# One more head's recency factor on GpSimd, and the projection one step later, in an audio tower kernel

## The edit

Head 6 joins the heads whose factor GpSimd applies, and its correction product on TensorE goes. On GpSimd, head 0's multiplication comes ahead of the maxima's parts, the sum of both averages moves ahead of head 6's multiplication, and the deviation of inputs moves from step 1 to step 2. On TensorE, `project` moves from step 6 to step 7. ScalarE's copy of the projected row (`h2_out`) moves from behind the last exponential of an iteration to behind the first of the next.

```diff
-BY_POOL = 2
+BY_POOL = (0, 1, 4, 5, 6)
@@ gpsimd: iteration
                 for h in range(NH):
+                    if h == 6 and begins_group(scan) and scan.group > 0:
+                        both_averages(scan.group)
+                    if i.exists and h in BY_POOL:
+                        near(i, h)
                     if h == 0 and nxt.exists:
                         max_parts(nxt)
-                    if i.exists and h % HG < BY_POOL:
-                        near(i, h)
                     if h == 1 and done.exists:
                         deviation(done)
-                    if h == 1 and begins_group(ahead) and ahead.group > 0:
+                    if h == 2 and begins_group(ahead) and ahead.group > 0:
                         deviation_of_inputs(ahead.group)
...
-                    if h == 6 and begins_group(scan) and scan.group > 0:
-                        both_averages(scan.group)
@@ scalar: iteration
                     if i.exists:
                         exps(i, h)
+                    if h == 0 and done.exists:
+                        h2_out(done)
...
-                    if h == 7 and old.exists:
-                        h2_out(old)
...
             run_pipeline(iteration)
+            h2_out(end[0])
@@ tensor: scores_t
-                if h % HG < BY_POOL:
+                if h in BY_POOL:
                     last.then_inc(s_st, 1)
                     return
@@ tensor: weigh
-                pe.wait_ge(s_near, row.count(2 * BY_POOL, BY_POOL * (g + 1)))
+                pe.wait_ge(s_near, row.count(len(BY_POOL), sum(h < HG * (g + 1) for h in BY_POOL)))
@@ tensor: iteration
-                    if h == 6 and old.exists:
-                        project(old)
                     if h == 6 and begins:
                         turn_rstd(ahead.group, nxt if nxt.exists else None)
+                    if h == 7 and old.exists:
+                        project(old)
```

## The computation

```python
attn = jnp.einsum('bhqd,bhkd->bhqk', q, k) / math.sqrt(hd)
pos = jnp.arange(seq_len)[None, :] - jnp.arange(seq_len)[:, None]
bias = jnp.where(pos <= 0, pos.astype(jnp.float32) * math.log(0.9), 0.0)
attn = jax.nn.softmax(attn + bias[None, None, :, :], axis=-1)
out = jnp.einsum('bhqk,bhkd->bqhd', attn, v).reshape(batch, seq_len, hidden)
return jnp.einsum('bsh,oh->bso', out, w_out) + b_out
h = h + attention(layernorm(h))          # then: h = h + ffn(layernorm(h))
```

## Where the time went without the edit

| | before |
|---|---|
| median of 3 runs | 989.68 us (989.24 to 989.74) |
| profiled execution: time / span of the core | 989.52 us / 987.7 us |
| granted TensorE clock, mean | 1.0 |
| busy: TensorE, its weight loads | 951.9 us (96%), 770.2 us (78%) |
| busy: VectorE, ScalarE, GpSimd | 830.4 us (84%), 741.0 us (75%), 467.8 us (47%) |
| chain that ended last | TensorE 89%, VectorE 3%, queue of SyncE 3%, DMA 2% |
| 310 to 360 us alone: TensorE, VectorE, ScalarE, GpSimd busy of 50 us | 50.00, 43.75, 41.36, 35.58 us |

### Profiler output for the unedited kernel

How to read it: one execution, slowest core, us unless ns; L and a number is a source line. 1 busy time by engine, 2 the same in 40 slices (tenths; PEclk the granted TensorE clock), 3 DMA queues, 4 the chain that set the end, 5 groups by cost and what they waited for, 6 DMA issues and landing times.

```text
span 987.7 us, 28194 instructions
## 1 busy us (share of the span) xinstructions
PE 951.9 (96%) x9216; PEld 770.2 (78%) x9216; DVE 830.4 (84%) x1710; ACT 741.0 (75%) x1838; POOL 467.8 (47%) x886
## 2 busy tenths in 40 slices
PE   3799999999999999999999999999999999999997
PEld 2577777777778777777778766788888888888886
DVE  5788888889888988988888884788889888888886
ACT  2278887888888888888888877767777767777774
POOL 4357767777767776776777645239200000000000
PEclk9999999999999999999999999999999999999999
DMA  2322322322323323323223220111111111111111
GB/s 55 93 66 78 94 70 79 97 73 75 95 76 80 91 80 92 80 76 93 77 73 94 69 55 18 43 45 51 44 46 50 45 48 48 48 49 47 50 47 40
DMA packets 115002, 64.94 MB, mean 66 GB/s; under 512 B 74638, under 2 KB 113814, under 8 KB 114866
## 3 DMA queue, kind: packets, MB, share of 16 engines
q1 hardware_dynamic: 114145, 62.94, 23.6%
q10 hardware_dynamic: 720, 0.20, 0.1%
HBM read 15.36 MB, written 16.38 MB: 32 GB/s over the span
## 4 chain that ended last, share of the span: by engine, by line
PE 89%; DVE 3%; SPq 3%; DMA 2%; issue 1%; ACT 1%; DVEq 0%; ACTq 0%
PE ps_st L1317 12%; PE ps_o L1342 12%; PE ps_s L1290 11%; PE ps_st L1534 8%; PE ps_qk L1550 8%; PE ps_s L1534 8%; PE ps_in L1550 8%; PE ps_tail L1376 3%; PE ps_st L1325 3%; PE ps_tail L1355 3%; PE ps_tail L1561 2%; PE ps_tail L1242 2%; SPq L409 1%; PE ps_qk L1242 1%; PE ps_qk L1255 1%
## 5 line engine op out<-in xcount | busy, mean ns | idle before, releaser
L920 DVE TENSOR_REDUCE mx<-ps_s 125x2 f32<-125x500 f32 x512 | 338.3, 670 | 67.2 <-PE ps_s L1290 64.7
L713 ACT ACTIVATE pt<-ps_st 125x500 f32<-125x500 f32 x512 | 305.4, 597 | 85.9 <-PE ps_st L1325 77.0
L1317 PE MATMUL ps_st<-stacks 100*125 100x250 bf16 x1024 | 204.4, 281 | 1.1 <-ACT pt L713 1.1
L1290 PE MATMUL ps_s<-stacks 96*125 96x250 bf16 x1024 | 199.7, 277 | 5.3 <-DVE mx L920 4.0
L608 POOL TENSOR_TENSOR pt<-pt,factor 125x250 f32<-125x250 f32 x256 | 167.6, 672 | 27.4 <-ACT pt L713 27.4
L1136 DVE TENSOR_TENSOR stacks<-stacks 128x1000 bf16<-128x1000 f32 x128 | 154.0, 1203 | 4.4
L1317 PEld LDWEIGHTS ps_st<-stacks 100*125 100x125 bf16 x1024 | 113.9, 137 | 33.9 <-ACT pt L713 21.4
L1290 PEld LDWEIGHTS ps_s<-stacks 96*125 96x125 bf16 x1024 | 124.5, 140 | 18.9 <-issue 11.4
L1342 PE MATMUL ps_o<-pt,v_sb 125*17 125x250 f32 x2048 | 133.7, 378 | 0.0
L783 ACT ACTIVATE stacks<-ps_st,b_sel 128x250 f32<-128x250 f32 x256 | 99.1, 471 | 38.5 <-PE ps_st L1534 38.5
L1134 DVE CAST stacks<-stacks 128x1000 bf16<-128x1000 f32 x128 | 86.9, 679 | 43.3 <-PE ps_qk L1550 24.5
(11 more groups left out here) (211 smaller groups left out, 1556.1 us busy)
## 6 DMA issues: line engine op xcount, KB each, us to landing
stacks<-parts SPq DMA_DIRECT2D x384, 62.5 KB, 2.5
h_rows<-h_all SPq DMA_DIRECT2D x64, 125.0 KB
stacks<-h_rows SPq DMA_DIRECT2D x64, 125.0 KB
out_h<-stacks SPq DMA_DIRECT2D x64, 125.0 KB
wf<-in_w SPq DMA_DIRECT2D x16, 256.0 KB, 3.7
xq_rows<-xq SPq DMA_DIRECT2D x48, 62.5 KB
xe_rows<-xe SPq DMA_DIRECT2D x48, 62.5 KB, 2.5
x_raw<-in_x SPq DMA_DIRECT2D x16, 125.0 KB, 3.2
```

The source lines that it names most:

```text
L713: act.activation(pt[0:P, h, :, :].rearrange("p a t -> p (a t)"), ps_st[h % 2][0:P, 0:NT * T], ACT.Exp, scale=LAMBDA).then_inc(s_exp, 1)
L920: dve.tensor_reduce(mx[0:P, row.u % 2, h * NT:(h + 1) * NT], ps_s[h % 2][0:P, 0:NT * T].rearrange("p (a t) -> p a t", a=NT), AX_X, ALU.max ...
L1290: last = pe.matmul(ps_s[h % 2][0:P, t * T:(t + 1) * T], head(0, row, h, ROWS_MAX, t * P, P), head(1, row, h, ROWS_MAX, 0, T), start=True, ...
L1317: last = pe.matmul(ps_st[h % 2][0:P, t * T:(t + 1) * T], head(1, row, h, ROWS_ALL, t * P, P), head(0, row, h, ROWS_ALL, 0, T), start=(t == ...
```

## Measured

Run time went down by 0.61%.

| | before | after |
|---|---|---|
| median of 4 runs each | 989.46 us (989.24 to 989.74) | 983.41 us (982.45 to 984.26) |
| ratio of the times | | 0.9939 (0.9928 to 0.9951) |
| profiled execution: time / span of the core | 989.52 us / 987.7 us | 983.04 us / 981.3 us |
| busy: TensorE, VectorE, ScalarE, GpSimd | 951.9, 830.4, 741.0, 467.8 us | 939.3, 830.3, 745.4, 506.0 us |

The kernel is 6.05 us faster.

A forecast was written before the change was run, and what follows sets the result against it. The prediction took TensorE to bound the attention stage: 989.7 - 7.0 us for the product, with nothing sure beyond it, is 982.7 us. It forecast 982.5 us, range 976.5 to 988 us.

The forecast's parts named there:

- TensorE bounds the stage: Attention stage: ScalarE's exponentials spend 85.9 us waiting, nearly all on TensorE's score products; TensorE's own row is almost without gaps.
- 64 x 0.11 us, all of it on the path: TensorE, attention stage: one correction product fewer in each of 64 rows, 0.11 us each, gains 7.0 us.
- GpSimd should fit: GpSimd, attention rows: one more multiplication of 0.67 us a row fits; maxima's parts near 314.8 us, TensorE's turn about 315.2 us.
- the projection's move would gain 0 to 6 us and lose 2 at most: TensorE, behind head 7's scores: 0.6 us of products cover VectorE's and ScalarE's lag; gain 0 to 6 us, loss at most 2.
- the danger at the rows with the weight split and at the turn of the maxima: GpSimd falls behind; the turn waits 0.4 us in 32 rows, scan-side work 0.2 us in 64: 992 to 1,008 us; slower 0.11.

## Looking back

### Why the prediction was right, and where its reasons were not

**The main cause.** The larger part of the gain is head 6's correction product, gone from the order of TensorE, which bounds the attention stage: 4.4 of some 6 us, once GpSimd's new order makes room for it. GpSimd's new order alone took 988.2 us (ratio to the kernel before 0.9985), 1.5 us; with head 6 on GpSimd as well 984.35 us (0.9941), so the product is worth 0.0044 or 4.4 us; with the projection's move as well, the whole change, 983.41 us (0.9939), 0.2 us more, which is inside the intervals. Taken in another sequence the shares are others: GpSimd's order and the projection's move, with the product left on TensorE, took 986.54 us (0.9963), so the move is worth 2.2 us ahead of the product and the product 2.4 us on top of it. The two overlap, since the move brings a wait that swallows the product's time in one row of four. The product alone does not do it: head 6 on GpSimd in the old order took 996.37 us, 0.66% slower than before.

**That TensorE bounds the stage** was right. Wherever a row's time (from one turn of the maxima on TensorE to the next) became longer or shorter and the reason was looked for, it was a product or a wait in TensorE's order; and ScalarE and VectorE, whose busy time stayed the same within 5 us, mostly waited for it.

**The sum "64 x 0.11 us, all of it on the path"** is the step that was mis-sized: 7.0 us were forecast for the product, and 4.4 us or 2.4 us came of it. A product does hold TensorE for 0.11 us, by the starts of its neighbours, not the 274 ns of its row. But it pays in full only where TensorE doesn't wait later in the same row. With the projection in its old place its removal gained 0.08 us in each kind of row, since the projection's second group of products, which needs ScalarE's copy of the turned heads, then started 0.14 us behind the first in place of 0.11 us; that is 4.4 us in all. In the final order, giving the product back to TensorE took 986.54 us, so there it was worth 2.4 us: 0.11 us in two rows of four, 0.02 us in the third, and nothing in the fourth, where a wait followed. That the forecast of 982.5 us came within a microsecond was luck in this: 1.5 us of GpSimd's order, which it had not counted, filled much of the gap.

**"GpSimd should fit"** was right, with little to spare: in the fullest rows the maxima's parts end 0.26 us before TensorE turns them, where the prediction had put 0.4 us. The prediction looked for the danger at the rows with the weight split and at the turn of the maxima. It was elsewhere. With head 6's multiplication ahead of the sum of both averages, GpSimd waits for head 6's exponential with the sum behind it, and TensorE's product that spreads the sum waits too: 0.71 us in one row of every four. The change avoids just that, by putting the sum first; with this move, and the inputs' deviation one step later, head 6 on GpSimd took 986.91 us in place of 996.37 us.

**That the projection's move would gain 0 to 6 us and lose 2 at most** held for the net, 0.2 us (2.2 us with the product still on TensorE), but the prediction missed that it would do both at once. In two rows of four it gave 0.12 to 0.22 us; that this is the other engines' lag, as thought, fits the timeline but was not tested by itself. In one row of four it took away what had covered ScalarE's copy of `rs_wide`, the token stage's reciprocal deviations: the turn of that copy on TensorE now follows the scores at once and finds it not ready, and the row is 0.39 us longer. That the two cancel was shown by taking the wait away: with that turn one step later, behind the last head's scores, the kernel took 977.23 us (ratio 0.9867), 1.3% faster than before. The diff shows the step that the projection left, and the question what it had covered there was not put.

**What stays open.** The intervals of the single runs are about 0.15% wide on each side, so all these shares are known to a microsecond or two; the row periods give 1.6 us (0.10 us x 16) for GpSimd's order and 5.1 us (0.32 us x 16) for the product behind it, against 1.5 and 4.4 us, and don't contradict. For the product on top of the projection's move they give 3.8 us (0.24 us x 16) against 2.4 us; part of the difference is in the stage's last seven row times, 65.49 us with the product on TensorE and 66.15 us with head 6 on GpSimd, which were not traced further. ScalarE's copy of the projected row moved with the projection in every kernel, and the deviation of inputs with GpSimd's other moves, so what they do alone isn't shown.

### What to carry to other kernels

Price a removed instruction by the distance between its neighbours' starts, and then ask in each kind of row whether the engine waits for something later in it; where it does, the removal buys nothing there. When work moves to an engine that runs in order, put what others wait for ahead of what must itself wait; here the place of one sum decided between 0.7% slower and 0.2% faster. When a block moves from one step to another, ask what its time had covered in the old place: here that was worth as much as the whole change (983.41 us against 977.23 us).

### What the runs showed of the hardware

The cost of a small power operation on GpSimd is large: 716 ns for 125 x 2 elements and 1,639 ns for 125 x 8, against 672 ns for a multiplication of 125 x 250; one of 20 x 250, behind the stage, took 40.7 us. GpSimd's multiplication kept its length, 672 ns before and 674 ns after, with a quarter more of them beside a VectorE that is busy 43 to 46 us of 50.

In four of the six experiments' profiles the granted clock stood at about 5 tenths in one slice, the second of forty (25 to 49 us), which is the lower level of 1.2 GHz, behind a first slice in which TensorE was 3 tenths busy. In the other two, and in those of the kernels before and after, that first slice was 3 tenths busy as well and the second stood at 9 tenths or more. The profile with the product back on TensorE, and then that of the whole change:

```profile
PEclk9599999999999999999999999999999999999999
```

```profile
PEclk9999999999999999999999999999999999999999
```

The 40 digits are slices of some 25 us. The whole change ran 982.45 us in an execution with a mean granted clock of 0.986 and 983.04 us in one at 1.000, so none of the differences above is put down to it.
